# Graph layer with layer norm on one core: own products added in PSUM onto the scaled neighbour sum, biases formed on GpSimd

## The chip, the cores and the metric

The kernel runs on one core of a Trainium2 chip. The metric is device time in microseconds (us) of one launch. A profile of one execution gives each engine's instructions: PE is TensorE (PEld its weight loads), DVE is VectorE, ACT is ScalarE, POOL is GpSimd, and SP issues DMAs.

## The reference, cut to what matters

There are B = 64 graphs of N = 128 nodes with H = 384 features. The adjacency is symmetric with ones on the diagonal and holds only 0 and 1 (it also serves as the relation index); inputs for which this does not hold are caught by a check that the kernel makes, and a slower general path behind it does not run here.

```python
adj = heads.astype(hs.dtype)
radj = jnp.swapaxes(adj, 1, 2)
ctx = jnp.matmul(adj, hs @ Wadj.T + badj) / deg_c[..., None]
ctx = ctx + jnp.matmul(radj, hs @ Wrev.T + brev) / rdeg_c[..., None]
ctx = ctx + hs @ Wself.T + bself
agg = jnp.einsum('bij,bijr->bir', adj, E[rels])
rel = agg @ Wr.T + br * deg[..., None]
...
rel = rel + ragg @ Wrr.T + brr * rdeg[..., None]
return ctx + rel
...
x = _layernorm(x + _L0_gnn_ref(...), axis=-1)
```

For a symmetric 0/1 adjacency this is, for each graph, adj @ (x (Wadj+Wrev)^T) / deg + x (Wself + I)^T + (a bias row times deg) + (a constant bias row), and then a layer norm over the 384 features.

## The kernel before, in words

Every fp32 factor is split into a high part (rounded to fp32r) and a low part (the rest), and a product of two such factors takes three fp32r products (high-high, low-high, high-low) of three 128-row chunks each: 9 matmuls of 384 columns, the function `products` (L374). Per graph TensorE runs:

- `products` into `ps_z`: z = x (Wadj+Wrev)^T; ACT copies its high part to `z_hi` (L573), DVE forms `z_lo` (L697).
- `neighbour_product` one graph later: the adjacency times `z_hi` (512 columns, of which the last 128 are the identity, which gives back the transposed adjacency for the check) and times `z_lo` (384 columns), into `ps_c` (L387, L389).
- `own_products` into `ps_s` (L374): x (Wself+I)^T, and `bias_product` (L418) on top of it: one matmul with only 64 rows, whose left factor `factors` holds the clipped degrees of the nodes (and ones), and whose right factor `bias_rhs` holds the bias rows.
- once in four graphs `degree_rows` (L411): a 512-column product with ones, from which DVE makes `factors` (L750).

ACT copies `ps_s` to `s_sb` (L554). DVE then forms `t_sum = ps_c * inv_deg + s_sb` (L785), checks the adjacency (L763), takes statistics (L793), and once in four graphs computes mean and variance by six small instructions (L799 to L809) and the inverse root by six more (L816 to L827). ACT normalises to `y_out` (L533). DVE also forms the low part of x (L691), ACT its high part (L515), with two slots for x parts; a slot is free when `s_done` of the graph two before it is reached.

Order: each engine follows a step list written by hand. Steps 0 to 7 and the last 8 are written out, and a hardware loop runs six times over 8 steps (`run_steps`). Graphs come in groups of G = 4 for loads, stores and the norm's small work. SP issues all DMAs, in order. GpSimd does nothing. At the start SP loads the table, x of graph 0, the three chunks of Wself, x of graph 1, then the chunks of Wadj and Wrev, the adjacency and the rest; TensorE starts with 10 warm-up products (L365), then the own products of graphs 0 and 1, then z.

Of the kernel before, what the change touches and what calls it, by code (L numbers as in the profile page):

```python
# [5 lines left out]
fp32 = mybir.dt.float32  # L27
fp32r = mybir.dt.float32r
i32 = mybir.dt.int32
ALU = mybir.AluOpType  # L30
# [10 lines left out]
UNROLL = 2 * G  # L41
ITERS = B // UNROLL
EPS = 1e-5
NORM_LAG = 6
WARM = 10
KB = 64
LOW = 32
# [3 lines left out]
C_SEL = C_ID + P  # L51
C_LIM = C_SEL + KB
C_END = C_LIM + 2

# [5 lines left out]
def constants():  # L60
# [5 lines left out]
    for m in (0, LOW):  # L66

        t[[B_R, B_RR], C_SEL + m] = 1.0

        t[B_SELF, C_SEL + m + 1] = 1.0  # L70
        t[[B_ADJ, B_REV], C_SEL + m + 2] = 1.0

        t[m, C_LIM:C_LIM + 2] = 0.0, N
        t[m + 1, C_LIM:C_LIM + 2] = 1.0, 1.0
        t[m + 2, C_LIM:C_LIM + 2] = 0.0, 1.0
# [3 lines left out]
def graph_layer(nc, x_t, adj, WadjT, WrevT, WselfT, rel_weights, bias_rows, table, count_to_80, out):  # L79
# [4 lines left out]
    with ExitStack() as ctx:  # L84
# [6 lines left out]

# [3 lines left out]
        ones_r = sb("ones_r", [P, P], fp32r)  # L95
        w_adj = sb("w_adj", [P, HC, H])
# [8 lines left out]
        e_sel = sb("e_sel", [R, 2, KB])  # L105
        biases = sb("biases", [5, H])
        bias_all = sb("bias_all", [KB, H], fp32r)
        bias_rhs = sb("bias_rhs", [KB, H], fp32r)

# [4 lines left out]
        t_sum = [sb(f"t_sum{s}", [P, G, H]) for s in range(2)]  # L114
        y_out = [sb(f"y_out{s}", [P, G, H]) for s in range(2)]
        factors = [sb(f"factors{s}", [KB, G, N], fp32r) for s in range(2)]
        deg = [sb(f"deg{s}", [P, G]) for s in range(2)]
        inv_deg = [sb(f"inv_deg{s}", [P, G]) for s in range(2)]
        stats = [sb(f"stats{s}", [P, G, 6]) for s in range(2)]
        moments = [sb(f"moments{s}", [P, 5, G]) for s in range(2)]  # L120
        var_eps = [sb(f"var_eps{s}", [P, G]) for s in range(2)]
        root = [sb(f"root{s}", [P, G]) for s in range(2)]
        newton = [sb(f"newton{s}", [P, 4, G]) for s in range(2)]
        rstd = [sb(f"rstd{s}", [P, G]) for s in range(2)]
        shift = [sb(f"shift{s}", [P, G]) for s in range(2)]
        odd_scratch = sb("odd_scratch", [P, N])

        x_hi = [sb(f"x_hi{s}", [P, HC * N], fp32r) for s in range(2)]
        x_lo = [sb(f"x_lo{s}", [P, HC * N], fp32r) for s in range(2)]
        z_hi = [sb(f"z_hi{s}", [P, H + P], fp32r) for s in range(2)]  # L130
        z_lo = [sb(f"z_lo{s}", [P, H], fp32r) for s in range(2)]
        s_sb = [sb(f"s_sb{s}", [P, H]) for s in range(2)]

        odd = sb("odd", [P, UNROLL])
        odd_sum = sb("odd_sum", [P, G])
# [792 lines left out]
```

## Time and profile before

| | before |
|---|---|
| median of three timed runs | 287.59 us (286.9 to 287.62) |
| span of the profiled execution, first to last instruction | 285.4 us |
| time of the profiled execution itself | not given; 287.59 us stands for it, 2.2 us around the span |
| PE busy | 274.8 us (96%) |
| DVE busy | 207.1 us (73%) |
| ACT busy | 142.6 us (50%) |
| POOL busy | 0.2 us |
| granted TensorE clock, mean of the span | 0.991 |
| moved by DMA | 31.81 MB, 111 GB/s mean |

Busy time of matmuls is pipelined and overlaps (a 384-column matmul is shown with some 336 ns, while the next one starts earlier), so what a matmul takes of TensorE's time is read from start to start.

### The profile page before, as it was taken

What the parts mean: (1) busy time and instruction counts of PE and PEld (TensorE: products, weight loads), DVE (VectorE), ACT (ScalarE), POOL (GpSimd) and SP (SyncE); (2) the same over time, 40 slices, a digit from 0 to 9 for tenths busy, and PEclk for the clock granted to TensorE, in tenths of its full rate; (3) what the DMA queues carried; (4) which work ended last, traced back from release to release, by engine and by line L of the source; (5) the groups of instructions that cost most, each with busy time, mean ns of one, the idle gap of its engine ahead of it and who ended that gap; (6) DMA issues with size and microseconds to landing.
All of it is one profiled execution on the core that took longest, in us unless ns stands there. A gap on an engine that the chain in (4) does not pass through costs nothing.

```text
span 285.4 us, 4952 instructions
## 1 busy us (share of the span) xinstructions
PE 274.8 (96%) x1378; PEld 238.7 (84%) x1378; DVE 207.1 (73%) x694; ACT 142.6 (50%) x297; POOL 0.2 (0%) x4
## 2 busy tenths in 40 slices
PE   7899999999999999999999999999999999999980
PEld 5768898888889888988988898898889889888960
DVE  2869777877777786877778777777868777787774
ACT  3443555546445554644555464455546445554542
POOL 0000000000000000000000000000000000000000
PEclk9999999999999999999999999999999999999996
DMA  6934030615425061432606143250624326030306
GB/s 197 358 100 149 1 110 1 194 66 149 110 84 173 0 189 68 147 110 83 174 0 195 62 147 110 88 169 0 180 77 147 110 86 172 0 110 3 110 1 224
DMA packets 27030, 31.81 MB, mean 111 GB/s; under 512 B 1030, under 2 KB 26891, under 8 KB 27019
## 3 DMA queue, kind: packets, MB, share of 16 engines
q1 hardware_dynamic: 27018, 31.67, 35.8%
q8 instruction: 5, 0.08, 0.1%
q14 instruction: 7, 0.05, 0.1%
HBM read 19.09 MB, written 12.58 MB: 111 GB/s over the span
## 4 chain that ended last, share of the span: by engine, by line
PE 93%; DVE 2%; DMA 2%; SPq 1%; issue 1%; ACT 0%; ACTq 0%
PE bank L374 74%; PE bank L418 8%; PE bank L387 5%; PE bank L389 4%; DMA w_self<-WselfT 2%; PE bank L411 1%; DVE stats L793 0%; SPq L297 0%; PE bank L453 0%; PE bank L455 0%; ACT y_out L533 0%; DVE t_sum L785 0%; PE bank L454 0%; ACT self_hi L521 0%; DVE odd_scratch L763 0%
## 5 line engine op out<-in xcount | busy, mean ns | idle before, releaser
L515 ACT CAST x_hi<-x_in 128x384 fp32r<-128x384 f32 x64 | 32.8, 512 | 108.2 <-PE bank L418 106.5
L785 DVE SCALAR_TENSOR_TENSOR t_sum<-bank,inv_deg,s_sb 128x384 f32<-128x384 f32 x64 | 39.5, 617 | 52.2 <-PE bank L389 49.9
L374 PE MATMUL bank<-nb_hi,x_hi 128*128 128x384 f32 x192 | 51.0, 373 | 0.0
L533 ACT ACTIVATE y_out<-t_sum,shift,rstd 128x384 f32<-128x384 f32 x63 | 44.4, 710 | 5.3 <-DVE shift L827 3.4
L374 PE MATMUL bank<-self_hi,x_hi 128*128 128x384 f32 x192 | 44.5, 338 | 1.1 <-ACT self_hi L521 1.1
L374 PE MATMUL bank<-self_lo,x_hi 128*128 128x384 f32 x192 | 44.1, 337 | 0.0
L374 PE MATMUL bank<-nb_lo,x_hi 128*128 128x384 f32 x192 | 43.9, 337 | 0.0
L374 PE MATMUL bank<-self_hi,x_lo 128*128 128x384 f32 x192 | 43.7, 336 | 0.0
L374 PE MATMUL bank<-nb_hi,x_lo 128*128 128x384 f32 x192 | 43.7, 336 | 0.0
L691 DVE TENSOR_TENSOR x_lo<-x_in,x_hi 128x384 fp32r<-128x384 f32 x64 | 35.5, 555 | 9.9 <-ACT x_hi L515 9.5
L374 PEld LDWEIGHTS bank<-nb_hi,x_hi 128*128 128x128 f32 x192 | 30.7, 188 | 12.1 <-issue 11.7
L374 PEld LDWEIGHTS bank<-self_hi,x_hi 128*128 128x128 f32 x192 | 34.4, 189 | 5.3 <-ACT self_hi L521 2.2
L573 ACT CAST z_hi<-bank 128x384 fp32r<-128x384 f32 x64 | 30.6, 479 | 13.7 <-PE bank L374 13.7
L697 DVE TENSOR_TENSOR z_lo<-bank,z_hi 128x384 fp32r<-128x384 f32 x64 | 35.3, 552 | 0.1
L793 DVE BATCH_NORM_STATS2 stats<-t_sum 128x6 f32<-128x384 f32 x64 | 35.2, 550 | 0.0
L374 PEld LDWEIGHTS bank<-self_lo,x_hi 128*128 128x128 f32 x192 | 34.3, 188 | 0.3 <-DVE self_lo L711 0.3
L374 PEld LDWEIGHTS bank<-self_hi,x_lo 128*128 128x128 f32 x192 | 34.2, 188 | 0.3 <-DVE x_lo L691 0.3
L374 PEld LDWEIGHTS bank<-nb_hi,x_lo 128*128 128x128 f32 x192 | 34.2, 188 | 0.0
L374 PEld LDWEIGHTS bank<-nb_lo,x_hi 128*128 128x128 f32 x192 | 34.2, 188 | 0.0
L554 ACT COPY s_sb<-bank 128x384 f32<-128x384 f32 x64 | 30.3, 473 | 4.8 <-PE bank L418 4.8
L418 PE MATMUL bank<-bias_rhs,factors 64*128 64x384 f32 x64 | 27.6, 433 | 0.0
L387 PE MATMUL bank<-z_hi,a_r 128*128 128x512 f32 x64 | 25.5, 398 | 0.0
(62 smaller groups left out, 193.5 us busy)
## 6 DMA issues: line engine op xcount, KB each, us to landing
x_in<-x_t SPq DMA_DIRECT2D x15, 768.0 KB, 4.5
out<-y_out SPq DMA_DIRECT2D x15, 768.0 KB, 3.9
adj_in<-adj SPq DMA_DIRECT2D x16, 256.0 KB, 4.3
out<-y_out SPq DMA_DIRECT2D x4, 192.0 KB, 2.7
w_self<-WselfT SPq DMA_DIRECT2D x3, 192.0 KB, 3.7
w_adj<-WadjT SPq DMA_DIRECT2D x3, 192.0 KB, 4.0
w_rev<-WrevT SPq DMA_DIRECT2D x3, 192.0 KB, 4.8
rel<-rel_weights SPq DMA_DIRECT2D x1, 424.0 KB
```

What stands on the lines that cost most here:

```text
L374: last = nc.tensor.matmul(bank[:, 0:H], lhs[slot][:, c * N:(c + 1) * N], rhs[:, c, :], start=(n == 0 and c == 0), stop=(closed and n == le ...
L387: nc.tensor.matmul(ps_c[of.slot][:, :], a, z_hi[of.slot][:, :], start=True, stop=False)
L389: nc.tensor.matmul(ps_c[of.slot][:, 0:H], a, z_lo[of.slot][:, :], start=False, stop=True).then_inc(c_done, 1)
L418: nc.tensor.matmul(ps_s[of.slot][:, 0:H], factors[of.gslot][:, of.j, :], bias_rhs[:, :], start=False, stop=True).then_inc(s_done, 1)
L515: nc.scalar.copy(x_hi[of.slot][:, :], x_in[of.gslot][:, of.j, :]).then_inc(x_hi_done, 1)
L533: nc.scalar.activation(y_out[done.gslot][:, done.j, :], t_sum[done.gslot][:, done.j, :], ACT.Identity, bias=shift[done.gslot][:, done.j:do ...
L554: nc.scalar.copy(s_sb[of.slot][:, :], ps_s[of.slot][:, 0:H]).then_inc(s_copied, 1)
L573: nc.scalar.copy(z_hi[at.slot][:, 0:H], ps_z[at.slot][:, 0:H]).then_inc(z_hi_done, 1)
L691: nc.vector.tensor_tensor(x_lo[of.slot][:, :], x_in[of.gslot][:, of.j, :], x_hi[of.slot][:, :].bitcast(fp32), ALU.subtract).then_inc(x_lo_ ...
L697: nc.vector.tensor_tensor(z_lo[of.slot][:, :], ps_z[of.slot][:, 0:H], z_hi[of.slot][:, 0:H].bitcast(fp32), ALU.subtract).then_inc(z_lo_don ...
L785: nc.vector.scalar_tensor_tensor(out=t_sum[of.gslot][:, of.j, :], in0=ps_c[of.slot][:, 0:H], scalar=inv_deg[of.gslot][:, of.j:of.j + 1], i ...
L793: nc.vector.bn_stats(stats[of.gslot][:, of.j, :], t_sum[of.gslot][:, of.j, :]).then_inc(stats_done, 1)
```

## The change: what it does

- `bias_product`, `degree_rows`, `factors` and `bias_rhs` go. The two bias rows are formed once at the start as full 128-row tiles `bias_deg` and `bias_one` (`bias_sums`, four products). For each graph GpSimd computes `b_all = bias_deg * deg + bias_one` in two instructions (`b_mul`, then `b_all`, four slots).
- `ps_s` and `ps_c` become one set of four banks `ps_t`. `neighbour_sum` writes the neighbour sum there; DVE (`seed`) replaces it in place by `bank * inv_deg + b_all`; `own_part` then adds the nine own products onto it. ACT copies the finished sum to `t_sum` (`copy_t`, 12 slots), and DVE takes the statistics from there; those of the last graph are taken from PSUM.
- `ps_z` has three banks, x parts six slots, `normalise` comes 8 steps behind (6 before).
- TensorE's order in step b is `neighbour_part(b)`, `neighbour_sum(b-1)`, `own_part(b-2)`, written out for all graphs without a hardware loop. At the start it goes chunk by chunk over the neighbour weights for three graphs at once, then the bias products, then two neighbour sums.
- Loads: x of graphs 0 to 2 and Wadj chunks alternate on SP, Wrev chunks are issued by ACT, Wself comes later, x of the second group before its adjacency.
- Mean and variance come from one `bn_aggr` per graph (four in a row per group), epsilon is added in the square root; the inverse root keeps six small instructions. The last four graphs are normalised in two runs of two.

```diff
+FIRST = 3
+X_SLOTS = 6
+Y_LAG = 8
...
+RUNS = [(g * G, G) for g in range(NG - 1)] + [(B - 4, 2), (B - 2, 2)]
...
-        ps_deg = banks[0]
-        ps_z = banks[2:4]
-        ps_s = banks[4:6]
-        ps_c = banks[6:8]
...
+        ps_z = banks[0:3]
+        ps_t = banks[3:7]
+        ps_flag = banks[7]
+        ps_bias = banks[6:8]
...
+            for c in range(HC):
+                load_x0(c)
+                sp.dma_start(w_adj[:, c, :], WadjT[c * P:(c + 1) * P, :]).then_inc(nb_w_in[c], 16)
...
-                nc.tensor.matmul(ps_s[of.slot][:, 0:H], factors[of.gslot][:, of.j, :], bias_rhs[:, :],
-                                 start=False, stop=True).then_inc(s_done, 1)
...
-                nc.tensor.matmul(ps_deg[:, :], ones_r[:, :], a_r[of.gslot][:, :, :],
-                                 start=True, stop=True).then_inc(deg_row_done, 1)
...
+            def first_neighbour_parts():
+                for c in range(HC):
+                    for b in range(FIRST):
+                        if c == 0:
+                            pe.wait_ge(x_hi_done, b + 1)
+                        if b == 0:
+                            pe.wait_ge(nb_hi_done, c + 1)
+                        z_term(b, c, x_hi, nb_hi)
+                    for b in range(FIRST):
+                        if c == 0:
+                            pe.wait_ge(x_lo_done, b + 1)
+                        z_term(b, c, x_lo, nb_hi)
+                    pe.wait_ge(nb_lo_done, c + 1)
+                    for b in range(FIRST):
+                        last = z_term(b, c, x_hi, nb_lo)
+                        if c == HC - 1:
+                            last.then_inc(z_done, 1)
...
+                pe.wait_ge(z_hi_done, b + 1)
+                if b % G == 0:
+                    pe.wait_ge(cast_done, b // G + 1)
+                if b < 2:
+                    pe.wait_ge(ident_r_done, b + 1)
+                if b == 3:
+                    pe.wait_ge(bias_copied, 2)
+                wait(pe, t_copied, b - 3)
+                nc.tensor.matmul(bank[:, :], a, z_hi[b % 2][:, :], start=True, stop=False)
+                pe.wait_ge(z_lo_done, b + 1)
+                nc.tensor.matmul(bank[:, 0:H], a, z_lo[b % 2][:, :], start=False, stop=True).then_inc(c_done, 1)
...
+            def own_part(b):
+                bank, s = ps_t[b % 4][:, 0:H], b % X_SLOTS
+                pe.wait_ge(seeded, b + 1)
+                pe.wait_ge(odd_done, b + 1)
+                for c in range(HC):
+                    if b == 0:
+                        pe.wait_ge(self_hi_done, c + 1)
+                    nc.tensor.matmul(bank, x_hi[s][:, c * N:(c + 1) * N], self_hi[:, c, :],
+                                     start=False, stop=False, skip_group_check=True)
+                for c in range(HC):
+                    nc.tensor.matmul(bank, x_lo[s][:, c * N:(c + 1) * N], self_hi[:, c, :],
+                                     start=False, stop=False, skip_group_check=True)
+                for c in range(HC):
+                    if b == 0:
+                        pe.wait_ge(self_lo_done, c + 1)
+                    last = nc.tensor.matmul(bank, x_hi[s][:, c * N:(c + 1) * N], self_lo[:, c, :],
+                                            start=False, stop=(c == HC - 1), skip_group_check=True)
+                last.then_inc(t_done, 1)
...
+            first_neighbour_parts()
+            bias_sums()
+            for b in range(FIRST - 1):
+                neighbour_sum(b)
+            for b in range(FIRST, B):
+                neighbour_part(b)
+                if b == FIRST:
+                    own_part(0)
+                neighbour_sum(b - 1)
+                own_part(b - 2)
+            neighbour_sum(B - 1)
+            own_part(B - 2)
+            own_part(B - 1)
...
+            def copy_t(b):
+                act.wait_ge(t_done, b + 1)
+                wait(act, y_done, b - 11)
+                nc.scalar.copy(t_sum[b % 12][:, :], ps_t[b % 4][:, 0:H]).then_inc(t_copied, 1)
...
+                nc.scalar.activation(root[:, first:first + count], mean_var[:, first:first + count, 1],
+                                     ACT.Sqrt, bias=eps_col[:, 0:1]).then_inc(root_done, 1)
...
+                act.dma_start(w_rev[:, c, :], WrevT[c * P:(c + 1) * P, :]).then_inc(nb_w_in[c], 16)
+            high_part_of_x(0)
+            for c in range(HC):
+                act.wait_ge(nb_sum_done, c + 1)
+                nc.scalar.copy(nb_hi[:, c, :], w_nb[:, c, :]).then_inc(nb_hi_done, 1)
+                if c + 1 < HC:
+                    high_part_of_x(c + 1)
+            cast(0)
+            high_part_of_z(0)
+            high_part_of_z(1)
+            for k in range(2):
+                act.wait_ge(bias_summed, k + 1)
+                nc.scalar.copy((bias_deg, bias_one)[k][:, :], ps_bias[k][:, 0:H]).then_inc(bias_copied, 1)
+            for c in range(HC):
+                act.wait_ge(identity_added, c + 1)
+                nc.scalar.copy(self_hi[:, c, :], w_self[:, c, :]).then_inc(self_hi_done, 1)
+            high_part_of_x(FIRST)
+            high_part_of_z(2)
+            high_part_of_x(FIRST + 1)
+            cast(1)
+            for b in range(FIRST, B):
+                if b > FIRST:
+                    copy_t(b - 3)
+                if b + 2 < B:
+                    high_part_of_x(b + 2)
+                if b - Y_LAG >= 0:
+                    normalise(b - Y_LAG)
+                high_part_of_z(b)
+                if b == FIRST:
+                    copy_t(b - 3)
+                if b % G == 1 and b // G + 1 < NG:
+                    cast(b // G + 1)
+                if b % G == 2:
+                    square_roots(b // G - 1)
...
+            nc.gpsimd.memset(eps_col[:, :], EPS).then_inc(eps_done, 1)
+            for b in range(B):
+                if b == 0:
+                    pool.wait_ge(bias_copied, 2)
+                if b % G == 0:
+                    pool.wait_ge(deg_done, b // G + 1)
+                wait(pool, bias_ready, b - 1)
+                nc.gpsimd.tensor_scalar(b_mul[b % 2][:, :], bias_deg[:, :], deg[:, b:b + 1], 0.0,
+                                        ALU.mult, ALU.add).then_inc(bias_scaled, 1)
+                pool.wait_ge(bias_scaled, b + 1)
+                wait(pool, seeded, b - 3)
+                nc.gpsimd.tensor_tensor(b_all[b % 4][:, :], b_mul[b % 2][:, :], bias_one[:, :],
+                                        ALU.add).then_inc(bias_ready, 1)
...
-                nc.vector.tensor_scalar(factors[s][:, :, :], ps_deg[0:KB, :].rearrange("p (j n) -> p j n", j=G),
-                                        tab[0:KB, C_LIM:C_LIM + 1], tab[0:KB, C_LIM + 1:C_LIM + 2],
-                                        ALU.max, ALU.min).then_inc(factors_done, 1)
...
+                bank = ps_t[b % 4][:, 0:H]
+                dve.wait_ge(c_done, b + 1)
+                dve.wait_ge(bias_ready, b + 1)
+                if b % G == 0:
+                    dve.wait_ge(inv_deg_done, b // G + 1)
+                nc.vector.scalar_tensor_tensor(out=bank, in0=bank, scalar=inv_deg[:, b:b + 1], in1=b_all[b % 4][:, :],
+                                               op0=ALU.mult, op1=ALU.add).then_inc(seeded, 1)
...
+                if b < B - 1:
+                    dve.wait_ge(t_copied, b + 1)
+                    nc.vector.bn_stats(stats[:, b, :], t_sum[b % 12][:, :]).then_inc(stats_done, 1)
+                else:
+                    dve.wait_ge(t_done, b + 1)
+                    nc.vector.bn_stats(stats[:, b, :], ps_t[b % 4][:, 0:H]).then_inc(stats_done, 1)
+            def means(r):
+                first, count = RUNS[r]
+                for b in range(first, first + count):
+                    dve.wait_ge(stats_done, b + 1)
+                    nc.vector.bn_aggr(mean_var[:, b, :], stats[:, b, :]).then_inc(means_done, 1)
...
+            for c in range(HC):
+                dve.wait_ge(nb_w_in[c], 32)
+                nc.vector.tensor_tensor(w_nb[:, c, :], w_adj[:, c, :], w_rev[:, c, :], ALU.add).then_inc(nb_sum_done, 1)
+                low_part_of_x(c)
+                dve.wait_ge(nb_hi_done, c + 1)
+                nc.vector.tensor_tensor(nb_lo[:, c, :], w_nb[:, c, :], nb_hi[:, c, :].bitcast(fp32),
+                                        ALU.subtract).then_inc(nb_lo_done, 1)
+            degrees(0)
             dve.wait_ge(table_in, 16)
             for s in range(2):
...
+                nc.vector.tensor_copy(z_hi[s][:, H:H + P], ident).then_inc(ident_r_done, 1)
+            dve.wait_ge(rel_in, 32)
+            for s, row in enumerate((1, NUM_BASE + 1)):
+                nc.vector.tensor_copy(e_sel[:, s, :],
+                                      rel[:, R_E + row:R_E + row + 1].to_broadcast([R, P])).then_inc(e_sel_ready, 1)
+            low_part_of_z(0)
+            low_part_of_z(1)
+            for c in range(HC):
+                dve.wait_ge(self_w_in[c], 16)
+                diagonal = w_self[:, c, c * P:(c + 1) * P]
+                nc.vector.tensor_tensor(diagonal, diagonal, ident, ALU.add).then_inc(identity_added, 1)
+            low_part_of_x(FIRST)
+            for c in range(HC):
+                dve.wait_ge(self_hi_done, c + 1)
+                nc.vector.tensor_tensor(self_lo[:, c, :], w_self[:, c, :], self_hi[:, c, :].bitcast(fp32),
+                                        ALU.subtract).then_inc(self_lo_done, 1)
+            for b in range(2):
+                seed(b)
+                check(b)
+            low_part_of_z(2)
+            low_part_of_x(FIRST + 1)
+            degrees(1)
+            for b in range(FIRST, B):
+                if b > FIRST:
+                    statistics(b - 3)
+                if b + 2 < B:
+                    low_part_of_x(b + 2)
+                done = b - 3
+                if done % G == G - 1:
+                    means(done // G)
+                if b % G == 3 and done >= G:
+                    inverse_roots(done // G - 1)
+                low_part_of_z(b)
+                seed(b - 1)
+                check(b - 1)
+                if b == FIRST:
+                    statistics(b - 3)
+                if b % G == 1 and b // G + 1 < NG:
+                    degrees(b // G + 1)
```

## Rows read from the trace of the kernel before

**Rows 1.** The page's chain of work that ended last, share of the span by engine.

```profile
PE 93%; DVE 2%; DMA 2%; SPq 1%; issue 1%; ACT 0%; ACTq 0%
```

**Rows 2.** Timeline of one graph: start us, us, engine, line, instruction, idle before.

```profile
143.66 0.48 PEld L374 LDWEIGHTS bank<-nb_hi,x_hi 128*128 128x128 f32 x3 [0.18 <-issue]
...
145.34 0.40 PE L387 MATMUL bank<-z_hi,a_r 128*128 128x512 f32 x1
...
145.57 0.33 PE L389 MATMUL bank<-z_lo,a_r 128*128 128x384 f32 x1
...
145.74 0.68 PE L374 MATMUL bank<-self_hi,x_hi 128*128 128x384 f32 x3
146.04 0.62 DVE L785 SCALAR_TENSOR_TENSOR t_sum<-bank,inv_deg,s_sb 128x384 f32<-128x384 f32 x1 [1.13 <-PE bank L389]
...
146.78 0.68 PE L374 MATMUL bank<-self_lo,x_hi 128*128 128x384 f32 x3
...
147.39 0.18 PEld L418 LDWEIGHTS bank<-bias_rhs,factors 64*128 64x128 f32 x1 [0.25 <-issue]
...
147.76 0.80 PE L374 MATMUL bank<-nb_hi,x_hi 128*128 128x384 f32 x3
```

**Rows 3.** Timeline of the graph before it, around the degree product.

```profile
141.41 0.39 PE L411 MATMUL bank<-a_r,ones_r 128*128 128x512 f32 x1
...
141.64 0.68 PE L374 MATMUL bank<-self_hi,x_hi 128*128 128x384 f32 x3
```

**Rows 4.** Busy time by engine over 61 graphs (window, length, busy, instructions).

```profile
22.89:276.49 253.60, 253.60 (x1297) 223.78 (x1296) 189.10 (x632) 129.09 (x271) 0.00 (x0) 1.00 0.33 101
```

**Rows 5.** Groups of instructions: count, busy us, mean ns.

```profile
L533 ACT ACTIVATE y_out<-t_sum,shift,rstd 128x384 f32<-128x384 f32 x63 | 44.4, 710 | 5.3 <-DVE shift L827 3.4 <-DVE rstd L825 1.5 <-issue 0.3
...
L785 DVE SCALAR_TENSOR_TENSOR t_sum<-bank,inv_deg,s_sb 128x384 f32<-128x384 f32 x64 | 39.5, 617 | 52.2 <-PE bank L389 49.9 <-ACT s_sb L554 1.3
L691 DVE TENSOR_TENSOR x_lo<-x_in,x_hi 128x384 fp32r<-128x384 f32 x64 | 35.5, 555 | 9.9 <-ACT x_hi L515 9.5 <-issue 0.3
...
L793 DVE BATCH_NORM_STATS2 stats<-t_sum 128x6 f32<-128x384 f32 x64 | 35.2, 550 | 0.0
...
L750 DVE TENSOR_SCALAR factors<-bank,tab 64x512 fp32r<-64x512 f32 x16 | 12.6, 788 | 0.0
...
L799 DVE TENSOR_TENSOR moments<-stats 128x4 f32<-128x4 f32 (+1 forms) x17 | 2.8, 165 | 0.1
...
L921 POOL MEMSET const-float32-0.0<- 128x1 f32 x1 | 0.1, 98 | 0.2 <-issue 0.2
...
L678 DVE MEMSET odd_sum<- 128x4 f32 x1 | 0.1, 62 | 0.8 <-PEq L921 0.8
```

**Rows 6.** Timeline of the first 23 us.

```profile
3.75 0.51 ACT L515 CAST x_hi<-x_in 128x384 fp32r<-128x384 f32 x1 [1.74 <-DMA x_in<-x_t]
...
7.25 0.29 DVE L705 TENSOR_TENSOR w_self<-w_self,tab 128x128 f32<-128x128 f32 x1 [1.10 <-DMA w_self<-WselfT]
...
15.71 0.86 PE L453 MATMUL bank<-rel,e_sel 128*64 128x384 f32 x2
...
17.93 0.79 PE L374 MATMUL bank<-nb_hi,x_hi 128*128 128x384 f32 x3
...
22.89 0.80 PE L374 MATMUL bank<-nb_hi,x_hi 128*128 128x384 f32 x3
```

**Rows 7.** Timeline of the end.

```profile
276.49 0.50 PE L387 MATMUL bank<-z_hi,a_r 128*128 128x512 f32 x1
...
280.92 0.16 DVE L825 TENSOR_TENSOR rstd<-newton 128x2 f32<-128x2 f32 x1
281.11 0.16 DVE L827 SCALAR_TENSOR_TENSOR shift<-moments,rstd 128x2 f32<-128x2 f32 x1
...
281.37 0.71 ACT L533 ACTIVATE y_out<-t_sum,shift,rstd 128x384 f32<-128x384 f32 x1 [1.74 <-DVE shift L827]
```

**Rows 8.** The end by windows: PE busy, ... , granted clock, DMA share, GB/s.

```profile
280.00:281.00 1.00, 0.19 (x2) 0.09 (x2) 0.83 (x7) 0.00 (x0) 0.00 (x0) 0.68 1.03 370
```

More of the change, by code:

```diff
@@ L113, in graph_layer @@
         a_r = [sb(f"a_r{s}", [P, G, N], fp32r) for s in range(2)]
-        t_sum = [sb(f"t_sum{s}", [P, G, H]) for s in range(2)]
+        b_mul = [sb(f"b_mul{s}", [P, H]) for s in range(2)]
+        b_all = [sb(f"b_all{s}", [P, H]) for s in range(4)]
+        t_sum = [sb(f"t_sum{s}", [P, H]) for s in range(12)]
         y_out = [sb(f"y_out{s}", [P, G, H]) for s in range(2)]
[L116 to L125, printed above, removed]
-        odd_scratch = sb("odd_scratch", [P, N])
[L128 to L135, printed above, removed]
+        deg = sb("deg", [P, B])
+        deg_one = sb("deg_one", [P, B])
+        inv_deg = sb("inv_deg", [P, B])
+        stats = sb("stats", [P, B, 6])
+        mean_var = sb("mean_var", [P, B, 2])
+        root = sb("root", [P, B])
+        newton = sb("newton", [P, 4, B])
+        rstd = sb("rstd", [P, B])
+        shift = sb("shift", [P, B])
+        odd_scratch = sb("odd_scratch", [P, N])
+        odd = sb("odd", [P, B + 1])
+        lone = sb("lone", [P, B])
         odd_total = sb("odd_total", [P, 1])
@@ new lines, in _ @@
+            pe.wait_ge(ones_r_done, 1)
+            for i in range(WARM):
+                nc.tensor.matmul(ps_t[i % 2][:, :], ones_r[:, :],
+                                 ones_r[:, :].unsqueeze(1).to_broadcast([P, 4, P]), start=True, stop=True)
+            first_neighbour_parts()
[8 more added lines that the diff above has]
+                own_part(b - 2)
@@ L537, in square_root @@
-            def square_root(s, part, count):
-                wait(act, var_eps_done, count)
-                nc.scalar.activation(root[s][:, part], var_eps[s][:, part], ACT.Sqrt).then_inc(root_done, 1)
-            def cast(of):
-                s = of.gslot
-                wait(act, adj_loaded[s], of.transfers())
-                wait(act, c_done, of.graphs(-1 - G - of.j))
-                wait(act, odd_done, of.graphs(-1 - G - of.j))
-                nc.scalar.copy(a_r[s][:, :, :], adj_in[s][:, :, :]).then_inc(cast_done, 1)
@@ L596, in _ @@
+            copy_t(B - 3)
+            for b in range(B - Y_LAG, B - 6):
+                normalise(b)
+            square_roots(RUN_OF[B - 3])
+            copy_t(B - 2)
+            for b in range(B - 6, B - 3):
+                normalise(b)
+            square_roots(RUN_OF[B - 1])
+            for b in range(B - 3, B - 1):
+                normalise(b)
             act.wait_ge(flag_ready, 1)
@@ new lines, in _ @@
+            last_run = RUN_OF[B - 1]
+            seed(B - 1)
+            check(B - 1)
+            statistics(B - 3)
+            means(last_run - 1)
+            inverse_roots(last_run - 1)
+            statistics(B - 2)
+            nc.vector.tensor_scalar(lone[:, :], deg[:, :], 0.5, None, ALU.is_lt).then_inc(lone_done, 1)
+            dve.wait_ge(lone_done, 1)
+            nc.vector.tensor_reduce(odd[:, B:B + 1], lone[:, :], AX.X, ALU.add).then_inc(lone_counted, 1)
+            dve.wait_ge(lone_counted, 1)
```

594 lines of the change are left out of this document (177 added, 417 removed).

## Prediction, before the change was run

> **What bounds the kernel now.** I read the chain of waits first: it lies on TensorE for 93% of the span [rows 1], so the time is what TensorE's stream takes, plus a head and a tail. Next the timeline of one graph in the middle [rows 2], from start to start, because the shown durations overlap. The stream of one graph runs from 143.66 to 147.76: 4.10 us. Six 384-column matmuls take 146.78 - 145.74 = 1.04 us, 0.1735 each; the 512-column one takes 145.57 - 145.34 = 0.23. Nineteen of the first kind and one of the second make 3.53 us. The other 0.57 us belongs to the one 64-row bias product: besides its own columns, the weight loads sit idle for 0.25 us before it and 0.18 us after it, with nothing to wait for. The degree product adds 141.64 - 141.41 = 0.23 us once in four graphs [rows 3], so a graph costs 4.10 + 0.06 = 4.16 on average, and 61 graphs took 253.60 us [rows 4], which is 4.157 each. In that window DVE was busy 189.10 us, 3.10 per graph, and ACT 129.09, 2.12 per graph: both follow TensorE. Before the window stands a head of 22.89 us [rows 6]; behind it (276.49) a tail of 8.9 us to the end of the span at 285.4.
>
> **The part that repeats.** TensorE loses the bias product (0.57 per graph) and the degree product (0.06) and gains nothing: the own products are the same nine matmuls on another bank. That leaves 3.53 us per graph, if nobody else is slower. So each other engine is held against 3.53.
>
> DVE: the seed has the form of the sum that it replaces, 0.617 [rows 5]. No row shows DVE writing to PSUM; I bound it by 0.550 (statistics) and 0.710 (ACT's normalisation, the longest 384-wide row) and take 0.617, since reading PSUM made no difference to DVE. Away go `factors` (0.788 / 4 = 0.20), six four-column instructions on the moments (6 x 0.165 / 4 = 0.25) and the sum of checks, one more such (0.04). In come four `bn_aggr` per four graphs, a form that no row shows: between 0.165 (a four-column instruction) and 0.550 (statistics over 384 columns); it works on six columns, so 0.165. DVE then needs 3.10 - 0.49 + 0.165 = 2.78 us per graph, and 3.26 with both upper bounds. Both are below 3.53, so DVE's edits cost nothing; the cover is TensorE's stream, and each 0.1 us above it would cost 64 x 0.1 = 6.4 us. ACT exchanges one copy out of PSUM for another and stays at 2.12.
>
> GpSimd: two 128x384 instructions per graph, the second after the first. Its only rows are one-column fills of 0.098 us; DVE's smallest fill took 0.062 [rows 5], a ratio of 1.6. DVE's rows of this width (0.555 with two inputs, 0.550 with one) give 1.1 us as the lower bound for the pair, and 1.6 times that, 1.75 us, as the upper. I take 1.75: GpSimd's own rows are the nearer. With four slots for `b_all` it works ahead, and 1.75 is half of 3.53, so nothing is charged. The Trainium skill (GPSIMD Engine Reference, Elementwise side-by-side cycle accounting) gives 4497 ns for a two-input add of 2048 columns, an estimate of 0.84 us for 384; by that the sum would be the same.
>
> The new wait: `own_part(b)` stands in TensorE's queue behind seed and check of graph b, and everything behind it on TensorE waits too. Between the neighbour sum of b and that point TensorE does `own_part(b-1)`, a `neighbour_part` and a `neighbour_sum`: 18 x 0.1735 + 0.40 = 3.53 us. Needed are 0.3 to get to DVE (as now: the last neighbour product gives way at 145.74, the sum starts at 146.04 [rows 2]), 0.62 for the seed and at most as much for the shorter check: 1.5 us. There are 2.0 us to spare, which also holds DVE's bursts: the inverse roots are six steps of 281.11 - 280.92 = 0.19 [rows 7], 1.2 us once in four graphs. The other new waits are wider: x parts have six slots, finished sums four banks. SP's queue orders loads before stores as before, with a group's x requested some five graphs ahead, and the loads took no time from TensorE before.
>
> **The head.** The old one ends at 22.89 with 58 products done. The new one I follow along the queues. x of graph 0 landed at 3.75 [rows 6] and comes as early now; the first Wadj and Wrev chunks are first and second in their queues, so about 4.2. Sum 0.55, cast 0.51: first product at 5.3. The first chunk's round needs x of graph 2, fifth in SP's queue; the fifth load of before, the third Wself chunk, was there at 7.25 [rows 6]. With cast and low part, and DVE busy with the second chunk, that is 8.65; four products later 9.3; 18 more, 12.4. The bias products: three took 17.93 - 15.71 = 2.2 us [rows 6], four take 3.0: 15.4. Behind them ACT has two copies out of PSUM, three casts of Wself chunks and the high part of x 3, which comes at 18.0; TensorE has done two neighbour sums by 16.2 and stands until then. `neighbour_part(3)` gets its low part at 18.65 and ends at 19.7. DVE goes on with three low parts of Wself (the form of L691, some 0.5 each back to back: 20.1), seed 0 and check 0: `own_part(0)` begins at 21.0, then a neighbour sum and `own_part(1)`: 24.5, with 60 products done. So the head is some 1.6 us longer for two products more. If x of graph 2 lands at 6.5 and ACT's queue is quicker, 22; if the first GpSimd instruction is late, 27.
>
> **The tail.** From 24.5, sixty steps of 3.53 are 212.0, to 236.5. Then a neighbour sum and two own parts, 3.5: 240.0. Before, from the start of the last neighbour sum (276.49) plus 0.40 to the end of the last normalisation (281.37 + 0.71 = 282.08) [rows 7] were 5.2 us, with the sum, statistics, six moments and, in between, the check on the path. Now: statistics 0.65, two `bn_aggr` 0.25, root 0.3, six steps 1.2, and the normalisation with 0.1 to get there, 0.8: 3.2, and 0.2 for ACT's queue, which has three older normalisations ahead of the last root: 243.4. The stores behind it took 285.4 - 282.08 = 3.3: 246.7 us of span. The profiled execution's own time isn't given; against the median its span leaves 2.2 us around it, so **249 us**, 38.7 below the median of 287.59.
>
> **Rivals.** (a) *The shared port.* GpSimd reads SBUF during x's low part, the one wide DVE instruction with both inputs in SBUF; if it has to wait for a GpSimd instruction (up to 0.9 us, half of 1.75), DVE takes 2.78 + 0.9 = 3.68 per graph, and the time is 249 + 60 x 0.15 = 258 us; with the upper bounds above, 4.16 and 287. For it: they work right behind each seed, in DVE's busy stretch. Against it: DVE then slips by less than the 0.75 us that it has left per graph. No row before shows the two engines together. The Trainium skill (SBUF - State Buffer, Who interferes with whom) says that a DVE instruction with two SBUF inputs contends with a GpSimd instruction that reads SBUF, and that the later one blocks fully; no run here shows it yet. I give 0.11. (b) *GpSimd becomes the bound.* If the pair takes p us per graph, the time is 249 + 60 x (p - 3.53); at p = 4.17 it is 287.6, and above that the kernel is slower than before. That is 2.4 times my upper bound, but GpSimd has no wide row here and its rows are rough: 0.04, say p = 4.5 and 307 us. (c) *The change doesn't do what it says:* the idle of 0.43 us around the bias product comes not from its 64 rows but from resuming a bank, and shows again at `own_part`. Then 64 x 0.43 = 27.5 us stay: 276 us. Against it: the own products start 0.17 us behind L389 on another bank without a gap [rows 2], and bias product and own products share a bank. 0.04. (d) *A longer head:* first GpSimd instructions that are slow, or a clock that falls while TensorE stands. Before, the clock was at full level while TensorE worked and for some 3 us after its last neighbour sum (276.49), and fell towards half between 280 and 281 [rows 7, 8]; the new head has stands of about 2 us. A few us at half rate: 251 to 255. 0.09.
>
> **How the numbers follow.** The forecast has 0.72: 249, own range 246 to 252 from the head's 22 to 27. (a), (b), (c) and (d) hold 0.28. The range that leaves out no more than 2 in 10 goes up to take in (d) and the near end of (a), and down by the head's 2.5 us and a tail that hides in the stores: 245.5 to 258. About 0.3% is what a measurement of this kernel can tell from no change; all cases but (b) and the far end of (a) are faster: faster 0.94, same 0.01, slower 0.05.
>
> **What would show it.** Matmul starts spaced 3.53 us per graph throughout, no L418-like idle, and the chain on TensorE until about 240 us. POOL busy 1.1 to 1.75 us per graph. The low part of x at 0.55 us in the mean; well above that, (a) holds. TensorE waiting for the seed in steady state would mean (a) or (b), and my forecast is wrong then; the same if the first own part begins later than 22 us.

## The result, and the profile after

| | before | after |
|---|---|---|
| median | 287.41 us (286.9 to 287.62, 4 runs) | 252.0 us (251.37 to 253.05, 4 runs) |
| span of the profiled execution, and its time | 285.4, not given | 249.8, 251.7 |
| mean granted clock | 0.991 | 0.978 |

The ratio is 0.8775 (95% interval 0.8752 to 0.8799): 35.4 us less, where 38.7 were forecast.

The page of the changed kernel: busy time of PE and POOL, and the chain of work that ended last [rows 1].

```profile
PE 238.1 (95%) x1300; PEld 230.0 (92%) x1300; DVE 193.6 (78%) x622; ACT 145.0 (58%) x297; POOL 114.2 (46%) x133
...
PE 90%; DVE 4%; DMA 2%; ACT 1%; issue 1%; SPq 0%; DVEq 0%
```

The chain still lies on TensorE. Its timeline of one graph in the middle, which answers to [rows 2] (start us, us, engine, line):

```profile
121.08 0.40 PE L333 MATMUL bank<-z_hi,a_r 128*128 128x512 f32 x1
...
121.32 0.33 PE L335 MATMUL bank<-z_lo,a_r 128*128 128x384 f32 x1
...
121.49 0.68 PE L345 MATMUL bank<-self_hi,x_hi 128*128 128x384 f32 x3
...
122.27 0.61 DVE L649 SCALAR_TENSOR_TENSOR bank<-bank,inv_deg,b_all 128x384 f32<-128x384 f32 x1
...
123.05 0.68 PE L285 MATMUL bank<-nb_hi,x_hi 128*128 128x384 f32 x3
...
124.61 0.40 PE L333 MATMUL bank<-z_hi,a_r 128*128 128x512 f32 x1
```

From one neighbour sum to the next are 124.61 - 121.08 = 3.53 us, with no idle between the matmuls; nine own products take 123.05 - 121.49 = 1.56. The whole steady stretch, by windows (length, busy and count of PE, PEld, DVE, ACT, POOL, then clock, DMA share, GB/s), answers to [rows 4]:

```profile
27.83:239.43 211.60, 211.60 (x1201) 208.82 (x1201) 172.21 (x555) 128.35 (x264) 105.17 (x119) 1.00 0.37 116
```

It holds 60 graphs at 3.527 us (4.157 before). DVE needs 2.87 us of that, ACT 2.14, GpSimd 1.75. The groups that the change brought, or that it made longer (count, busy us, mean ns, idle before), beside [rows 5]:

```profile
L539 POOL TENSOR_TENSOR b_all<-b_mul,bias_one 128x384 f32<-128x384 f32 x64 | 71.8, 1122 | 53.5 <-DVE bank L649 50.1
...
L535 POOL TENSOR_SCALAR b_mul<-bias_deg,deg 128x384 f32<-128x384 f32 x64 | 43.2, 676 | 61.6 <-DVE deg L636 43.8 <-ACT bias_one L485 17.9
L622 DVE TENSOR_TENSOR x_lo<-x_in,x_hi 128x384 fp32r<-128x384 f32 x64 | 42.0, 657 | 3.1 <-ACT x_hi L431 3.1
L649 DVE SCALAR_TENSOR_TENSOR bank<-bank,inv_deg,b_all 128x384 f32<-128x384 f32 x64 | 39.4, 616 | 0.6 <-PE bank L335 0.6
...
L673 DVE BATCH_NORM_AGGREGATE mean_var<-stats 128x2 f32<-128x6 f32 x64 | 6.2, 156 | 0.0
...
L721 DVE TENSOR_TENSOR self_lo<-w_self,self_hi 128x384 fp32r<-128x384 f32 x3 | 2.6, 921 | 0.0
```

The seed costs 0.616, as the sum that wrote to SBUF did; low parts, which read two tiles in SBUF, became longer. The head, from the timeline, beside [rows 6]:

```profile
8.56 0.44 PE L285 MATMUL bank<-nb_hi,x_hi 128*128 128x384 f32 x1 [1.51 <-ACT x_hi L431]
...
15.18 0.81 PE L362 MATMUL bank<-rel,e_sel 128*128 128x384 f32 x2
...
20.33 1.13 PE L285 MATMUL bank<-nb_hi,x_hi 128*128 128x384 f32 x3 [1.20 <-ACT x_hi L431]
...
20.78 2.61 DVE L721 TENSOR_TENSOR self_lo<-w_self,self_hi 128x384 fp32r<-128x384 f32 x3
...
24.22 0.76 PE L345 MATMUL bank<-self_hi,x_hi 128*128 128x384 f32 x3 [0.85 <-DVE bank L649]
...
27.83 0.68 PE L285 MATMUL bank<-nb_hi,x_hi 128*128 128x384 f32 x3
```

And the same head by windows; the last but two figures are the granted clock:

```profile
10.00:12.00 2.00, 2.00 (x9) 2.00 (x8) 1.75 (x8) 0.22 (x1) 0.00 (x0) 0.59 1.07 378
12.00:14.00 2.00, 2.00 (x9) 2.00 (x8) 0.00 (x0) 0.00 (x0) 0.00 (x0) 0.56 1.07 362
...
20.00:22.00 2.00, 1.67 (x6) 1.68 (x7) 1.69 (x3) 2.00 (x5) 1.92 (x3) 0.65 0.00 1
22.00:24.00 2.00, 1.38 (x5) 0.87 (x3) 2.00 (x4) 0.48 (x1) 1.92 (x3) 0.50 0.79 227
```

TensorE stood for 1.5 us before 8.56 and for 1.2 us before 20.33. Its clock, at 2.4 GHz before, was at 1.2 GHz from about 10.3 to 13.8 and from about 20.6 to 24.0 (worked out from the windows): 9 matmuls in 2 us where there are 13 at full level. The first fall came only some 1.8 us after the long stand had ended, so these rows alone don't show that the stands caused it; the runs on the head below bear on that.

### The profile page after: what moved, and what is told of

Read it like the earlier page. It is cut to its first block, busy times and chain, and to the rows that moved or that the text cites. A ratio compares the mean times of both kernels' runs of the same rounds, so it can differ in the third digit from the quotient of the medians.

```text
span 249.8 us, 4447 instructions
## 1 busy us (share of the span) xinstructions
PE 238.1 (95%) x1300; PEld 230.0 (92%) x1300; DVE 193.6 (78%) x622; ACT 145.0 (58%) x297; POOL 114.2 (46%) x133
## 4 chain that ended last, share of the span: by engine, by line
PE 90%; DVE 4%; DMA 2%; ACT 1%; issue 1%; SPq 0%; DVEq 0%
PE bank L285 40%; PE bank L345 13%; PE bank L348 13%; PE bank L353 13%; PE bank L333 6%; PE bank L335 4%; DMA w_adj<-WadjT 2%; DVE self_lo L721 1%; DVE bank L649 0%; DVE w_nb L699 0%; DVE stats L663 0%; ACT self_hi L488 0%; PE bank L364 0%; SPq L224 0%; DVE y_out L767 0%
## 5 line engine op out<-in xcount | busy, mean ns | idle before, releaser
L539 POOL TENSOR_TENSOR b_all<-b_mul,bias_one 128x384 f32<-128x384 f32 x64 | 71.8, 1122 | 53.5 <-DVE bank L649 50.1
L450 ACT COPY t_sum<-bank 128x384 f32<-128x384 f32 x63 | 30.1, 478 | 79.4 <-PE bank L353 79.4
L535 POOL TENSOR_SCALAR b_mul<-bias_deg,deg 128x384 f32<-128x384 f32 x64 | 43.2, 676 | 61.6 <-DVE deg L636 43.8
L285 PE MATMUL bank<-nb_hi,x_hi 128*128 128x384 f32 x192 | 45.6, 346 | 2.7 <-ACT x_hi L431 2.7
L285 PE MATMUL bank<-nb_hi,x_lo 128*128 128x384 f32 x192 | 44.9, 342 | 0.3 <-DVE x_lo L622 0.3
L285 PE MATMUL bank<-nb_lo,x_hi 128*128 128x384 f32 x192 | 45.0, 344 | 0.0
L622 DVE TENSOR_TENSOR x_lo<-x_in,x_hi 128x384 fp32r<-128x384 f32 x64 | 42.0, 657 | 3.1 <-ACT x_hi L431 3.1
L345 PE MATMUL bank<-self_hi,x_hi 128*128 128x384 f32 x192 | 43.4, 335 | 0.8 <-DVE bank L649 0.8
L649 DVE SCALAR_TENSOR_TENSOR bank<-bank,inv_deg,b_all 128x384 f32<-128x384 f32 x64 | 39.4, 616 | 0.6 <-PE bank L335 0.6
L285 PEld LDWEIGHTS bank<-nb_hi,x_hi 128*128 128x128 f32 x192 | 35.2, 193 | 4.3 <-ACT x_hi L431 3.5
```

The lines of the kernel that those rows point to most:

```text
L285: return nc.tensor.matmul(ps_z[b % 3][:, 0:H], lhs[b % X_SLOTS][:, c * N:(c + 1) * N], rhs[:, c, :], start=(c == 0 and lhs is x_hi and rhs ...
L345: nc.tensor.matmul(bank, x_hi[s][:, c * N:(c + 1) * N], self_hi[:, c, :], start=False, stop=False, skip_group_check=True)
L535: nc.gpsimd.tensor_scalar(b_mul[b % 2][:, :], bias_deg[:, :], deg[:, b:b + 1], 0.0, ALU.mult, ALU.add).then_inc(bias_scaled, 1)
L539: nc.gpsimd.tensor_tensor(b_all[b % 4][:, :], b_mul[b % 2][:, :], bias_one[:, :], ALU.add).then_inc(bias_ready, 1)
L622: nc.vector.tensor_tensor(x_lo[b % X_SLOTS][:, :], x_in[(b // G) % 2][:, b % G, :], x_hi[b % X_SLOTS][:, :].bitcast(fp32), ALU.subtract).t ...
L649: nc.vector.scalar_tensor_tensor(out=bank, in0=bank, scalar=inv_deg[:, b:b + 1], in1=b_all[b % 4][:, :], op0=ALU.mult, op1=ALU.add).then_i ...
```

## The experiments

All of them ran beside the kernel before, whose medians were 287.1 to 287.4 us.

**Where the 0.63 us per graph come from.** The kernel before, with the bias product on 128 rows; the added rows hold zeros.

```diff
-KB = 64
-LOW = 32
+KB = 128
+LOW = 64
```

> The kernel before, with the bias product on all 128 rows instead of 64 (the added rows are zeros in both factors; the output is the same). Theory: the idle of 0.43 us around the bias product comes from its 64 rows, so it goes when the product has the shape of its neighbours; the product then costs about 0.17 us instead of 0.57, 64 x 0.40 = 25 us less: about 262 us, and the weight loads of L418 show no idle before them. Rival (c of the prediction): it comes from going back to a bank that other products have left open; then nothing changes, 287 us.

Measured: 263.39 us, ratio 0.9166 (0.9151 to 0.9182). Its timeline around the bias product:

```profile
142.71 0.19 PEld L418 LDWEIGHTS bank<-bias_rhs,factors 128*128 128x128 f32 x1
142.88 0.33 PE L418 MATMUL bank<-bias_rhs,factors 128*128 128x384 f32 x1
...
143.06 0.69 PE L374 MATMUL bank<-nb_hi,x_hi 128*128 128x384 f32 x3
```

The product now takes 143.06 - 142.88 = 0.18 us instead of 0.57, and no idle is noted at its weight load. So it was the shape: two lines of the old kernel give 24 of the 35 us. The stream loses 64 x 0.63 = 40 us in all (an estimate from [rows 2] and [rows 3]), and the longer head takes back some 5. The changed kernel shows the same idle once, in the head, where its bias products of 5 rows stand between products of 128 rows:

```profile
16.56 0.29 PEld L364 LDWEIGHTS bank<-biases,tab 5*128 5x128 f32 x2 [0.55 <-issue]
...
18.04 0.19 PEld L333 LDWEIGHTS bank<-z_hi,a_r 128*128 128x128 f32 x1 [0.54 <-issue]
```

The Trainium skill (TensorEngine Tiling (Array Packing), Key Properties) says that a change of the tiling mode drains TensorE; the 64-row product between 128-row ones fits that, at 0.4 us each. The runs show the cost of the shape, not that a drain is its reason.

**How much room GpSimd has.** The changed kernel with one, and with two, more two-input GpSimd instructions per graph.

```diff
+                for k in range(1):  # 2 in the second kernel
+                    nc.gpsimd.tensor_tensor(b_more[:, :], b_mul[b % 2][:, :], bias_one[:, :],
+                                            ALU.add).then_inc(more_done, 1)
+                    pool.wait_ge(more_done, 1 * b + k + 1)
```

> The changed kernel, with one more two-input instruction per graph on GpSimd between b_mul and b_all, into a tile that nobody reads. GpSimd then needs about 1.8 + 1.1 = 2.9 us per graph. Theory: GpSimd's work is hidden behind TensorE's 3.53 us, so only the first biases come later: 252 to 254 us. Rival (a, shared port): the low part of x is held up longer (its mean goes from 0.66 to 0.8 us and more), DVE passes 3.53 us per graph, and the time goes to 258 us or above.

> The same with two more instructions: GpSimd needs about 4.0 us per graph, above TensorE's 3.53. Theory: GpSimd becomes the bound and the time follows it, 252 + 60 x 0.5 = 282 us (280 to 292, with TensorE waiting for the seed). Rival: the four slots and the work ahead hide this too, or the extra instructions cost less than their rows show: below 260 us.

Measured: 265.65 us with one (ratio to before 0.9236, 0.9217 to 0.9255), 289.97 with two (1.0081, 1.0063 to 1.0098). With two the theory held: the seed waited 20.2 us in all for GpSimd's tile, and the time, 0.8% above the kernel before, is the same within 2%. With one it fell, and the rival's time and its low part of x came true, though not its sum for DVE. The steady part by windows, to be held against the changed kernel's below (966 matmuls):

```profile
60.00:230.00 170.00, 164.92 (x904) 156.54 (x903) 154.99 (x419) 98.65 (x204) 134.18 (x139) 1.00 0.38 120
```

With 904 matmuls a graph took 3.77 us. DVE was busy for 3.4 of them and GpSimd for 3.0, both below 3.53; the seed waited only once for GpSimd's tile (1.3 us). So neither engine was full, but DVE was held up. The timeline of DVE and GpSimd around one inverse root (start us, us), and one of the own parts after it:

```profile
146.61 1.21 POOL L545 TENSOR_TENSOR b_all<-b_mul,bias_one 128x384 f32<-128x384 f32 x1
146.87 0.17 DVE L686 RECIPROCAL newton<-root 128x4 f32<-128x4 f32 x1
...
147.07 0.77 DVE L688 TENSOR_TENSOR newton<-newton 128x4 f32<-128x4 f32 x1
...
147.76 0.16 DVE L689 TENSOR_SCALAR newton<-newton 128x4 f32<-128x4 f32 x1
147.80 0.58 POOL L537 TENSOR_SCALAR b_mul<-bias_deg,deg 128x384 f32<-128x384 f32 x1
147.88 0.52 DVE L691 SCALAR_TENSOR_TENSOR newton<-mean_var,newton 128x4 f32<-128x4 f32 x1
...
148.43 0.16 DVE L694 SCALAR_TENSOR_TENSOR rstd<-newton 128x4 f32<-128x4 f32 x1
148.47 1.02 POOL L541 TENSOR_TENSOR b_more<-b_mul,bias_one 128x384 f32<-128x384 f32 x1
...
148.62 0.88 DVE L697 SCALAR_TENSOR_TENSOR shift<-mean_var,rstd 128x4 f32<-128x4 f32 x1
...
150.84 0.77 PE L347 MATMUL bank<-self_hi,x_hi 128*128 128x384 f32 x3 [0.38 <-DVE odd_scratch L661]
```

The low part of x in the same run, as a group (count, busy us, mean ns, idle before):

```profile
L628 DVE TENSOR_TENSOR x_lo<-x_in,x_hi 128x384 fp32r<-128x384 f32 x64 | 55.0, 860 | 3.1 <-ACT x_hi L433 3.1
```

Instructions with two tiles from SBUF, even of four columns, take up to 0.88 instead of 0.16 us. Each of the three long ones (L688, L691, L697) began while a GpSimd instruction ran and ended within 0.02 us of its end; L694, which began in a gap of GpSimd's, kept 0.16. Those with one tile stay at 0.16 here, and the low part of x takes 0.86 in the mean. The inverse root takes 2.63 us instead of 0.95. In one graph of four TensorE then waits for the low part of z and for the seed and the short check behind it: its own parts begin at 142.91, 146.44, 150.84 and 154.46, which is one step of 4.40 among steps of 3.5 to 3.6. This is the rule of the Trainium skill (SBUF - State Buffer, Who interferes with whom) that the prediction named, and this run agrees with it: who comes second waits for the whole instruction. In the changed kernel the six of the inverse root keep 0.16 us, since GpSimd stands in that part of the four-graph cycle, here from 124.62 to 127.06, waiting for a free slot of `b_all`:

```profile
125.35 0.16 DVE L685 SCALAR_TENSOR_TENSOR newton<-mean_var,newton 128x4 f32<-128x4 f32 x1
...
127.06 1.03 POOL L539 TENSOR_TENSOR b_all<-b_mul,bias_one 128x384 f32<-128x384 f32 x1 [2.43 <-DVE bank L649]
```

**Whether that hold-up costs the changed kernel anything.** GpSimd forms the biases of the first four graphs only; the other 60 graphs add stale ones, so 60 bias tiles are left out of the computation.

```diff
-            for b in range(B):
+            for b in range(4):
...
-                dve.wait_ge(bias_ready, b + 1)
+                dve.wait_ge(bias_ready, min(b + 1, 4))
```

> The changed kernel, with GpSimd forming the biases of the first four graphs only; later graphs add these (wrong) biases again, so this leaves out 60 of 64 bias tiles. Theory: GpSimd's reading holds up the low part of x (0.66 us in the mean where it took 0.555 before), but this is hidden behind TensorE: the mean of L622 goes back to about 0.56 us and the time stays at 251 to 252.5 us. Rival: the hold-up reaches TensorE's stream somewhere, and the time falls by more than 1 us.

Measured: 253.1 us (251.35 to 254.08; ratio 0.8806, 0.8766 to 0.8845). The mean of L622 went to 0.544 us, and the time did not fall; the steady part of this kernel, by windows:

```profile
60.00:230.00 170.00, 170.00 (x965) 167.72 (x965) 132.70 (x445) 105.30 (x217) 0.00 (x0) 1.00 0.39 125
```

And the same window of the changed kernel:

```profile
60.00:230.00 170.00, 170.00 (x966) 167.77 (x965) 138.48 (x445) 105.55 (x219) 85.56 (x97) 1.00 0.39 125
```

The same matmuls in the same 170 us, with 5.8 us less on DVE: the hold-up is hidden. The runs of this kernel differ among themselves by more than the 1 us that the rival asks for, so the windows decide: in its profiled execution (253.94 us) the clock was at half in the head from 8 to 14 and from 22 to 28 us.

**Whether the gain needs GpSimd.** The bias tile by one DVE instruction per graph.

```diff
-                nc.gpsimd.tensor_scalar(b_mul[b % 2][:, :], bias_deg[:, :], deg[:, b:b + 1], 0.0,
-                                        ALU.mult, ALU.add).then_inc(bias_scaled, 1)
...
+                nc.vector.scalar_tensor_tensor(out=b_all[b % 4][:, :], in0=bias_deg[:, :], scalar=deg[:, b:b + 1],
+                                               in1=bias_one[:, :], op0=ALU.mult, op1=ALU.add).then_inc(bias_ready, 1)
```

> The changed kernel, with the bias tile formed by one DVE instruction per graph (bias_deg times the degree plus bias_one) instead of two on GpSimd. Theory: GpSimd is not what the gain needs: DVE had 2.87 us per graph, loses 0.10 of hold-up and gains 0.55 to 0.62: 3.3 to 3.4, still below 3.53, and the three low parts of Wself are not held up in the head: 250 to 253 us. Rival: with so little left, DVE's waits for ACT and its bursts no longer fit (in the run with one more GpSimd instruction 3.4 us of DVE work per graph gave 3.76 us per graph): 258 to 266 us.

Measured: 252.27 us (249.77 to 253.71; ratio 0.8755, 0.8712 to 0.8797), no different from the changed kernel. In the same window DVE is busy 156.18 us, 3.24 per graph, and TensorE does its 966 matmuls:

```profile
60.00:230.00 170.00, 170.00 (x966) 167.77 (x966) 156.18 (x495) 104.40 (x216) 0.00 (x0) 1.00 0.39 125
```

The gain doesn't need GpSimd. In the four runs of this one kernel time and clock go together: 249.77 us with a mean granted clock of 0.996, and 252.2, 252.34 and 253.71 with 0.974 to 0.977. The first is the profiled one. Its clock stayed at full level in the whole head, although TensorE stood there for 1.20 and 1.59 us:

```profile
18.36 0.79 PE L285 MATMUL bank<-nb_hi,x_hi 128*128 128x384 f32 x3 [1.20 <-ACT x_hi L431]
...
21.84 0.76 PE L345 MATMUL bank<-self_hi,x_hi 128*128 128x384 f32 x3 [1.59 <-DVE bank L645]
...
20.00:22.00 2.00, 0.41 (x3) 0.19 (x2) 1.91 (x6) 0.51 (x2) 0.00 (x0) 1.00 0.86 219
```

So a stand of this length doesn't by itself bring the clock down.

**The head.** First, fillers where TensorE stands: 21 products with ones, whose results nobody reads.

```diff
+                            if b == 2:
+                                filler(6)
                             pe.wait_ge(x_hi_done, b + 1)
...
+                            if b == 2:
+                                filler(2)
                             pe.wait_ge(x_lo_done, b + 1)
...
+            filler(5)
             for b in range(FIRST, B):
                 neighbour_part(b)
                 if b == FIRST:
+                    filler(8)
                     own_part(0)
```

> The changed kernel, with 21 more warm-up products (into a bank that nobody reads then) put where TensorE stands in the head. Theory: the clock fell to half twice in the head because TensorE stood, which cost some 3 us in the first three graphs' products and in neighbour_part(3); with fillers the granted clock stays at full level, the bias products begin some 1.5 us earlier, and the time falls by 1 to 2.5 us, to about 250 us. Rival: the head is set by ACT's and DVE's queues (high and low parts) alone, and the half clock is hidden there: 252 us, or 253 where fillers come late.

Measured: 249.84 us (249.72 to 249.9; ratio 0.8692, 0.8677 to 0.8706), as the theory had it. The clock stays at full level (windows, beside those above):

```profile
10.00:12.00 2.00, 2.00 (x13) 2.00 (x12) 1.52 (x8) 0.00 (x0) 0.00 (x0) 1.00 1.07 376
12.00:14.00 2.00, 2.00 (x12) 1.80 (x11) 0.22 (x1) 0.73 (x2) 0.00 (x0) 1.00 1.06 365
```

The bias products begin at 13.42 instead of 15.18, and the four runs lie within 0.2 us of each other, where those of the changed kernel lie within 1.7. In all 19 runs of the four kernels with fillers, this one and the three that have them below, the mean granted clock was 0.991 or more; of the 20 runs of the changed kernel and of the four variants of it above, only the one of 249.77 us reached that. Then the order on ACT and DVE, alone and with the fillers:

```diff
             cast(0)
+            for c in range(HC):
+                act.wait_ge(identity_added, c + 1)
+                nc.scalar.copy(self_hi[:, c, :], w_self[:, c, :]).then_inc(self_hi_done, 1)
+            high_part_of_x(FIRST)
             high_part_of_z(0)
...
```

> The changed kernel, with the high and low parts of Wself and of x of graph 3 made before the z parts and the bias copies on ACT and DVE, in the time in which both stand in the head (12 to 15 us). Theory: the second stand of TensorE (for x of graph 3, then for the first seed) comes from that order and from GpSimd holding up the three low parts of Wself (0.92 instead of 0.55 us each): the first own part begins some 2 to 3 us earlier, and the time falls to 249 to 250 us. Rival: Wself and x of graph 3 land too late for it (they are issued behind 2.4 MB): no gain, or a loss because the z parts now wait: 252 to 254.

> Both: that order and the 21 fillers. Theory: the two head losses are separate ones (the half clock while the first z products run, the order behind the bias products), so the gains add: 246 to 248 us. Rival: they are the same stand counted twice: 249 to 250, no better than the fillers alone.

Measured: 250.48 us (ratio 0.8718, 0.8696 to 0.874) and 249.39 (0.8685, 0.8668 to 0.8702). The order alone gained 1.5 us, three quarters of the least expected, though own part 0 began at 20.95 instead of 24.22; together there was hardly more than with the fillers alone. The timeline of the second told why: own part 0 could have begun at 20.3, but stood behind the eight fillers until 22.2, and the second seed waited 0.84 us for GpSimd. So the last two kernels have only the first eight fillers and form the first two bias tiles on DVE; they differ in the other 62, on DVE or on GpSimd.

> The changed kernel with the early Wself order, with the 8 fillers of the first stand only, and with every bias tile formed on DVE in one instruction. In the run with both, the eight fillers before the first own part ended 2 us after its seed was there, and the second bias came only when GpSimd had made it. Theory: without these two the first own part begins at 19 to 20 us, the fourth step at 23 instead of 26, and the time is 246 to 248 us. Rival: the stands come back without the late fillers and the clock falls again: 249 to 251.

> The same, with the first two bias tiles on DVE and the other 62 on GpSimd as in the changed kernel. Theory: in steady state it makes no difference who forms the biases (both leave DVE below 3.53 us per graph), so it is within 1 us of the run with all on DVE: 246 to 248. Rival: DVE's work of 3.24 us per graph in the other run costs something that GpSimd saves: this one is faster by more than 1 us.

Measured: 246.44 us (246.28 to 248.56; ratio 0.8601, 0.8578 to 0.8623) with all on DVE, 247.1 (246.97 to 247.74; 0.8614, 0.8602 to 0.8625) with GpSimd. The first of them, in the timeline:

```profile
13.18 0.81 PE L372 MATMUL bank<-rel,e_sel 128*128 128x384 f32 x2
...
18.53 0.68 PE L355 MATMUL bank<-self_hi,x_hi 128*128 128x384 f32 x3
...
22.07 0.68 PE L285 MATMUL bank<-nb_hi,x_hi 128*128 128x384 f32 x3
```

The fourth step begins at 22.07 instead of 27.83. Both are faster than the changed kernel, by 5.6 and 4.9 us. The rival, that GpSimd saves something, falls. The kernel with all on DVE may be some 0.7 us the faster one: five of its six runs lie at 246.28 to 246.49, below all of the other's, but the sixth took 248.56, and the two intervals overlap. In the steady window both do 966 matmuls; in the second's head TensorE stood for 0.38 us before 25.33, after GpSimd had held up two DVE instructions (x's low part took 1.00 us, the four-column one on the degrees 0.95). These two kernels leave out the late fillers and take the first two bias tiles from GpSimd at once, so which of the two gave how much of the last 2 to 3 us isn't shown.

## Why the prediction was right, point by point

*What bounds.* Right: TensorE's stream did, and still does; [rows 2] gave 3.53 us per graph and 3.527 was measured. That the idle around the bias product belongs to its 64 rows was shown by the 128-row run, and rival (c) falls.

*DVE and GpSimd against 3.53.* Right in what it decided. `bn_aggr` took 0.156 (0.165 taken), the seed 0.616 (0.617), DVE 2.87 per graph (2.78), the difference being the hold-up of the low part of x. GpSimd's pair took 1.12 + 0.68 = 1.80 in the means of its instructions, just above the upper bound of 1.75, and GpSimd was busy for 1.75 per graph in the steady stretch. The estimate of 0.84 us from the Trainium skill (GPSIMD Engine Reference, Elementwise side-by-side cycle accounting) for the two-input add was too low: 1.12.

*Rival (a), the shared port.* Its mechanism is there, its price here is not: low parts take 0.10 us more, inside DVE's spare time. By the sign that I had named, a low part well above 0.55 us, it holds (0.66); by the time it doesn't. I had put its threshold at the sum for DVE alone. The run with one more instruction shows that it decides earlier and on other rows than I had: DVE's small instructions. There it cost 13.7 us with DVE at 3.4 us per graph. Rival (b) did not come true; it had to be made, with two more instructions, at 290 us.

*The head.* This is the term that was mis-sized: 24.5 forecast, 27.83 measured, 3.3 us more, where the whole span missed by 3.1 (249.8 against 246.7). I had named a first own part later than 22 us as a sign that the forecast is wrong; it began at 24.22, so the forecast's head failed by its own sign, and the time of 252.0 lies at the end of its own range and inside that of rival (d). Three causes. The first product of graph 2 began at 8.56, and the first round ended 1.3 us late (10.59, the next round's first product, against 9.3). The trace shows no wait for the landing of x of graph 2: its cast on ACT (8.00) stands behind the cast of the second weight chunk (7.58), before which ACT waited 1.27 us for DVE's sum, and its low part on DVE (9.07) stands behind two more instructions on weight chunks. I had these queues too short. The 18 products behind it took 15.18 - 10.59 = 4.6 us instead of 3.1, the half clock: rival (d), which I kept apart from the forecast with 0.09, came true together with it. With fillers the same 18 products took 13.42 - 10.29 = 3.1 us, as forecast, and the time was 249.84; that and the four runs with DVE's biases put the price of the clock at 2 to 2.5 us. And the three low parts of Wself took 2.5 us until the first seed (20.78 to 23.31) instead of 1.5, held up by GpSimd's first instructions; in the run with DVE's biases they took 1.49.

*The middle, the tail.* 211.6 against 212.0. The tail, from the timeline:

```profile
239.43 0.40 PE L333 MATMUL bank<-z_hi,a_r 128*128 128x512 f32 x1
...
246.21 0.71 ACT L469 ACTIVATE y_out<-t_sum,shift,rstd 128x384 f32<-128x384 f32 x1 [0.48 <-DVE shift L691]
```

From the last neighbour sum to the last normalisation are 246.92 - 239.43 = 7.5 us (6.9 forecast), and 2.9 from there to the end (3.3). Around the span lay 251.7 - 249.8 = 1.9 (2.2). These errors of up to 0.6 us have both signs and cancel; that is luck.

What is left open: with the stands filled the mean clock was 0.991 or more in every run, but why, without fillers, it fell in some executions of one kernel and not in another (249.77 to 253.71 us with DVE's biases) was not tried.

## What to carry to other kernels

Read a stream's time from start to start, and look for idle that names no waiting partner: one product of another row count cost as much as three of its neighbours, and padding it with zeros alone gave two thirds of this gain. Sum every engine against the bound before work is moved, but a sum is not enough where two engines share a port: small dependent instructions on one can wait for a long one on the other, and what hides it is a phase, not a spare share. Follow the head as its own kernel; once the steady part is tight, some 5 us lay in its order, in the stands around which the clock fell, and in a helper engine's first results together.

## What the runs showed of the hardware that I had not expected

- A 64-row product between 128-row ones cost 0.57 us against 0.18 for the same columns on 128 rows. The 5-row products in the changed kernel's head left 0.55 us of weight-load idle before and 0.54 behind them.
- GpSimd's two-input instruction of 384 columns took 1.12 us in the mean, 1.03 in the median and 0.99 at the least; its one-input one 0.68, 0.59 and 0.58.
- DVE instructions of four columns with both inputs in SBUF took up to 0.88 us when they began beside a running GpSimd instruction, and 0.16 otherwise. One input is not always enough to be safe: the four-column maximum on the degrees, with one, took 0.94 once beside a GpSimd add, in the head of the run with both the order and the fillers, and 0.17 in the median.
- In the changed kernel's head TensorE's clock went from 2.4 to 1.2 GHz for some 3 us, twice, around stands of 1.2 and 1.5 us. In one run of a variant it stayed at 2.4 GHz through stands of 1.2 and 1.6 us, and at the old kernel's end for some 3 us after the last products [rows 8].
